# A fused attention and feed-forward kernel: the first phase's loads, early x tiles, small scalings, weight maxima and weight loads rearranged

## What was changed

Context tiles 0 to 10 are loaded in groups of four, four and three tiles, and 11 to 14 in pairs, each load covering one column block of all tiles of a group; x tiles 0 and 1 are loaded first, and their statistics, scaling and rounding stand ahead of the loop. For context tiles 8 to 31 the rounding add moves from VectorE to GpSimd. The five small operations of `x_factors` move from GpSimd to VectorE as three, and two small two-scalar scalings are written with a tensor as second operand. The weight maxima and sums move from VectorE to ScalarE (absolute value or square with an accumulated sum, so Wa and Wb get a root of a sum of squares, an upper bound of the maximum) and spread over steps 0 to 20. The weights of the preparation have two sets of buffers and are loaded two steps ahead. The per-row powers ahead of the second phase are done four tiles at a time.

```diff
-STAT, PREP = 9, 24
+PREP = 24
 X_RING, C_RING = 7, 11
 GROUPS, GROUP_ROWS, CHUNK = 16, 64, 8
 TABLE_STEPS = tuple(PER_BATCH * b - 11 for b in range(1, B))
 C_BEFORE_TURN = {b: PER_BATCH * b - 11 + C_EVICT if b else -1 for b in range(B)}
 W_TURN_AFTER = PREP - 3 + C_EVICT
+STAT_STEPS = 21
+C_GROUPS = ((0, 4), (4, 4), (8, 3))
+C_PAIRS = {11: 2, 12: 0, 13: 2, 14: 0}
+X_EARLY, NORM_COLS = 2, 4
+PREP_TILES = (25, 26, 27)
...
+        RAW_EARLY = [rings[1][:, 2], rings[1][:, 3], rings[2][:, 2]]
+        RAW_LATE = [XP[tile % X_RING] for tile in PREP_TILES]
+
+        def raw(kind, r):
+
+            if r % 2 == 0:
+                return RAW[kind]
+            return (RAW_EARLY if r < KB // 2 else RAW_LATE)[kind]
...
+        def maxima_of(j):
+            return [m for m in range(PER_BATCH, TILES)
+                    if j == (min(m - C_MAX + 1, -4) if m < 2 * PER_BATCH else m - C_MAX)]
+
+        def stats_of(j):
+            return [t for t in range(3 * KB) if t * STAT_STEPS // (3 * KB) == j]
...
+        def load_c_columns(eng, m, count, k, sig):
+
+            b, i = divmod(m, PER_BATCH)
+            at = m % C_RING
+            ring = (tern, wb_hi, wb_lo)[at // 4][:].rearrange("p e n -> p (e n)").bitcast(F32)
+            dst = ring[k::KB, (at % 4) * D:(at % 4 + count) * D].rearrange("p (r q) -> p r q", q=P)
+            src = c_columns[b, k][:, i * CHUNK:(i + count) * CHUNK]
+            eng.dma_start(dst, src).then_inc(sig.sem, 16)
...
-            for m in range(0, PER_BATCH, 2):
-                load_c(m)
+                count = C_PAIRS.get(m, 1)
+                if count == 0:
+                    return
+                after(sp, c_q, m + count - 1 - C_RING)
+                if count == 2:
+                    for k in range(KB):
+                        load_c_columns(sp, m, count, k, c_in[m % C_RING])
+                else:
+                    for r in range(CHUNK):
+                        load_c_rows(sp, m, r)
+
+            for n in range(X_EARLY):
+                sp.dma_start(XP[n], rows(x_rows, n)).then_inc(x_in[n].sem, 16)
+            for g, (first, count) in enumerate(C_GROUPS):
+                for k in range(KB // 2):
+                    load_c_columns(sp, first, count, k, c0_in[g])
...
             def load_prep(r):
-                if r == 0:
+                if r < 2:
                     sp.wait_ge(st_red.sem, st_red.at(3 * KB - 1))
                     sp.wait_ge(c_q.sem, c_q.at(TILES - 1))
                 else:
-                    sp.wait_ge(w_lo_set.sem, w_lo_set.at(r - 1))
-                    sp.wait_ge(w_tern.sem, w_tern.at(r - 1))
-                for kind, t in enumerate((W0, WA_RAW, WB_RAW)):
-                    sp.dma_start(weight_slot(t, kind), weight_tile(kind, r)).then_inc(wp_in.sem, 16)
+                    sp.wait_ge(w_lo_set.sem, w_lo_set.at(r - 2))
+                    sp.wait_ge(w_tern.sem, w_tern.at(r - 2))
+                if r == KB // 2 + 1:
+                    sp.wait_ge(x1_out.sem, x1_out.at(PREP_TILES[-1]))
+                    sp.wait_ge(e_sq.sem, e_sq.at(PREP_TILES[-1]))
+                for kind in range(3):
+                    sp.dma_start(weight_slot(raw(kind, r), kind), weight_tile(kind, r)).then_inc(wp_in[r % 2].sem, 16)
...
-            load_c(PER_BATCH)
+            for n in range(X_EARLY):
+                turn_x(n)
+            load_x(2)
+            load_x(3)
...
+                for t in stats_of(j + 1):
+                    load_stat(t)
...
+                for r in range(KB):
+                    late = 1 if r % 2 and r > KB // 2 else 2
+                    if j == PREP - late + r:
+                        load_prep(r)
...
-            def x_factors(n):
-
-                pool.wait_ge(x_am.sem, x_am.at(n, 2))
-                pool.tensor_scalar(xd[:], xsafe[:, n % 2], -AMP / FP8_MAX, 1.0, ALU.mult, ALU.mult).then_inc(x_d.sem, 1)
-                pool.wait_ge(x_d.sem, x_d.at(n, 1))
-                pool.tensor_scalar(xt1[:], xd[:], SPLIT7, 1.0, ALU.mult, ALU.mult).then_inc(x_d.sem, 1)
-                pool.wait_ge(x_d.sem, x_d.at(n, 2))
-                pool.tensor_tensor(xt2[:], xt1[:], xd[:], ALU.subtract).then_inc(x_d.sem, 1)
-                pool.wait_ge(x_d.sem, x_d.at(n, 3))
-                pool.tensor_tensor(xdh[:, n % 4], xt1[:], xt2[:], ALU.subtract).then_inc(x_d.sem, 1)
-                pool.wait_ge(x_d.sem, x_d.at(n, 4))
-                pool.tensor_tensor(xdl[:, n % 4], xd[:], xdh[:, n % 4], ALU.subtract).then_inc(x_d.sem, 1)
 
             def x_low(n):
...
             def c_round(m):
+                if m >= PER_BATCH:
+                    pool.wait_ge(c_s.sem, c_s.at(m))
+                    pool.tensor_tensor(C[m % C_RING], C[m % C_RING], CSTEP, ALU.add).then_inc(c_u.sem, 1)
                 pool.wait_ge(c_u.sem, c_u.at(m))
                 after(pool, c_fill, m - 2)
...
+            def row_norms(first, count):
+                cols = slice(first, first + count)
+                pool.wait_ge(e_sq.sem, e_sq.at(first + count - 1))
+                pool.tensor_scalar(ea[:, cols], row_tab[:, cols, 1], (1.0 + RMS_EPS) / D, RMS_EPS * LN_EPS, ALU.mult,
+                                   ALU.add).then_inc(g_pool.sem, 1)
+                pool.wait_ge(g_pool.sem, g_pool.at(first // NORM_COLS, 1))
+                pool.tensor_tensor(ec[:, cols], ea[:, cols], neg_half[:, cols], ALU.pow).then_inc(g_pool.sem, 1)
+                pool.wait_ge(e_max.sem, e_max.at(first + count - 1))
+                pool.tensor_tensor(eab[:, cols], row_ab[:, cols], half_pow[:, cols], ALU.pow).then_inc(g_pool.sem, 1)
...
+                if PREP <= j < PREP + TILES // NORM_COLS - 1:
+                    row_norms((j - PREP) * NORM_COLS, NORM_COLS)
+
+            row_norms(TILES - NORM_COLS, NORM_COLS)
...
-            for m in range(1, PER_BATCH, 2):
-                for r in range(CHUNK):
-                    load_c_rows(act, m, r)
-            act.wait_ge(const_in.sem, 48)
-            act.activation(gate[:], gate_in[:], ACT.Tanh).then_inc(gates.sem, 1)
-            act.activation(GSQ[:], gamma_b[:], ACT.Square).then_inc(gsq.sem, 1)
+            for g, (first, count) in enumerate(C_GROUPS):
+                for k in range(KB // 2, KB):
+                    load_c_columns(act, first, count, k, c0_in[g])
...
+            def weight_stat(t):
+                act.wait_ge(st_in[t % 2].sem, st_in[t % 2].at(t // 2))
+                act.activation(WST[t % 2][:], WST[t % 2][:], ACT.Abs if t < KB else ACT.Square,
+                               accum_out=wst[:, t:t + 1]).then_inc(st_red.sem, 1)
+
+            for n in range(X_EARLY):
+                centre(n)
+            for n in range(X_EARLY):
+                x_scale(n)
+            for n in range(X_EARLY):
+                x_high(n)
+            act.wait_ge(const_in.sem, 48)
+            act.activation(gate[:], gate_in[:], ACT.Tanh).then_inc(gates.sem, 1)
+            act.activation(GSQ[:], gamma_b[:], ACT.Square).then_inc(gsq.sem, 1)
...
+            def round_add(v, s, s_sig, u_sig, n):
                 dve.wait_ge(s_sig.sem, s_sig.at(n))
                 dve.tensor_tensor(v, v, s, ALU.add).then_inc(u_sig.sem, 1)
 
             def x_round_start(n):
                 after(dve, x_q, n - 1)
-                round_start(XC[n % 3][:], XSTEP, x_v, x_s, x_u, n)
+                round_step(XC[n % 3][:], XSTEP, x_v, x_s, n)
+                round_add(XC[n % 3][:], XSTEP, x_s, x_u, n)
 
             def c_round_start(m):
                 after(dve, c_q, m - 1)
-                round_start(C[m % C_RING], CSTEP, c_v, c_s, c_u, m)
+                round_step(C[m % C_RING], CSTEP, c_v, c_s, m)
+                if m < PER_BATCH:
+                    round_add(C[m % C_RING], CSTEP, c_s, c_u, m)
...
-                dve.tensor_scalar(xsafe[:, i], xam[:], xrstd[:, i:i + 1], ACT_EPS, ALU.mult, ALU.max).then_inc(x_am.sem, 1)
+                dve.scalar_tensor_tensor(out=xsafe[:, i], in0=xam[:], scalar=xrstd[:, i:i + 1], in1=eps8, op0=ALU.mult,
+                                         op1=ALU.max).then_inc(x_am.sem, 1)
                 dve.wait_ge(x_am.sem, x_am.at(n, 2))
                 dve.reciprocal(xrec[:], xsafe[:, i]).then_inc(x_am.sem, 1)
                 dve.wait_ge(x_am.sem, x_am.at(n, 3))
-                dve.tensor_scalar(xk[:, i], xrec[:], xrstd[:, i:i + 1], FP8_MAX, ALU.mult, ALU.mult).then_inc(x_k.sem, 1)
+                dve.scalar_tensor_tensor(out=xk[:, i], in0=xrec[:], scalar=xrstd[:, i:i + 1], in1=top8x, op0=ALU.mult,
+                                         op1=ALU.mult).then_inc(x_k.sem, 1)
+                x_factors(n)
+
+            def x_factors(n):
+                d, hi, lo = xsafe[:, n % 2], xdh[:, n % 4], xdl[:, n % 4]
+                dve.scalar_tensor_tensor(out=xt2[:], in0=d, scalar=SPLIT7, in1=d, op0=ALU.mult,
+                                         op1=ALU.subtract).then_inc(x_d.sem, 1)
+                dve.wait_ge(x_d.sem, x_d.at(n, 1))
```

(121 more changed lines are left out.)

48 lines of the change are left out of this document (24 added, 24 removed).

## What the kernel has to compute

```python
x = x + tanh(g_xattn[0]) * einsum(fp8_1x128(layernorm(x)), fp8_128x128(ctx))
x = x + tanh(g_ffn[0])   * ternary_linear(int8(rms_norm(layernorm(x)) * gamma), w0)
x = x + tanh(g_xattn[1]) * attention(q=layernorm(x), k=ctx, v=ctx)      # 8 heads
x = x + tanh(g_ffn[1])   * moe_top2(layernorm(x), router_w, Wa, Wb)     # 8 experts
```

## Baseline

| what | before |
|---|---|
| median of three runs | 2176.89 us |
| the profiled execution's own time, its span | 2178.21 us, 2176.4 us |
| busy in the span: TensorE, VectorE, ScalarE, GpSimd | 86%, 74%, 57%, 42% |
| busy in 100 to 200 us: the same engines | 89.40, 97.19, 73.23, 83.15 us |
| busy in 303 to 389 us (86 us): the same | 64.86, 84.06, 59.19, 68.19 us |
| busy in 471 to 486 us (15 us): the same | 11.77, 14.21, 9.86, 8.07 us |
| granted clock in 303 to 389, 389 to 441, 1000 to 1050 us | 0.92, 1.00, 1.00 |
| issue of one context load of 64 KB on the queue | 0.60 us |
| first operation of the second phase | 585.15 us |

### Profiler output for the unedited kernel

One profiled execution on the slowest core, in us unless ns is written; L12 is line 12 of the kernel. 1 busy time (PEld: TensorE's weight loads), 2 busy tenths in 40 slices (PEclk: granted clock), 3 DMA queues, 4 the chain that ended last, 5 costly groups with the idle time before them and its releaser, 6 DMA issues.

```text
span 2176.4 us, 26455 instructions
## 1 busy us (share of the span) xinstructions
PE 1881.9 (86%) x8968; PEld 845.8 (39%) x8968; DVE 1603.7 (74%) x2297; ACT 1247.6 (57%) x2011; POOL 909.7 (42%) x1290
## 2 busy tenths in 40 slices
PE   1398768967548999999999999999999999999997
PEld 0144334423213444444444444444444444444443
DVE  5899989997356777777777777677777777777761
ACT  2677657765145556556565656556655656565650
POOL 2687868763223333333333333333333333333320
PEclk9999889988768999999999999999999999999998
DMA  5465656667447888887888787888888787878781
GB/s 142 137 158 149 196 144 188 165 184 203 131 89 141 167 162 162 159 163 153 169 158 172 159 170 151 160 168 165 157 160 165 153 166 161 170 159 170 129 151 43
DMA packets 924743, 339.97 MB, mean 156 GB/s; under 512 B 850753, under 2 KB 899905, under 8 KB 924609
## 3 DMA queue, kind: packets, MB, share of 16 engines
q1 hardware_dynamic: 920000, 336.19, 72.2%
q10 hardware_dynamic: 4608, 2.10, 0.4%
HBM read 92.83 MB, written 33.55 MB: 58 GB/s over the span
## 4 chain that ended last, share of the span: by engine, by line
DVE 35%; issue 18%; ACT 18%; PE 11%; POOL 9%; DMA 5%; SPq 4%; POOLq 0%; ACTq 0%; DVEq 0%
ACT slot L704 8%; DVE tiny L1227 7%; DVE tiny L970 5%; POOL tiny L567 5%; ACT arena L696 5%; POOL tiny L565 3%; PE sc L809 3%; DMA slot<-slot 3%; SPq L280 3%; DVE slot L1231 3%; ACT tiny L690 2%; DVE arena L1239 2%; DVE slot L1214 2%; DMA probs<-slot 2%; ACT slot L718 2%
## 5 line engine op out<-in xcount | busy, mean ns | idle before, releaser
L1231 DVE SCALAR_TENSOR_TENSOR slot<-arena,tiny,slot 128x1024 f16<-128x1024 f32 x256 | 328.4, 1283 | 313.7 <-ACT slot L704 313.7
L866 PE MATMUL sc<-arena,slot 128*128 128x512 f16 x1536 | 376.9, 386 | 34.6 <-ACT arena L696 24.9
L704 ACT ACTIVATE slot<-arena,tiny 128x1024 f16<-128x1024 f32 x256 | 293.7, 1147 | 178.3 <-POOL tiny L567 164.8
L565 POOL TENSOR_SCALAR tiny<-tiny 128x1 f32<-128x1 f32 x256 | 98.9, 386 | 698.1 <-ACT arena L696 698.1
L1227 DVE TENSOR_REDUCE tiny<-sc 128x1 f32<-128x1024 f32 x256 | 306.3, 1206 | 16.9 <-PE sc L866 16.5
L696 ACT ACTIVATE arena<-sc,tiny,head_tab 128x1024 f32<-128x1024 f32 x256 | 308.4, 1205 | 8.6
L690 ACT ACTIVATE tiny<-tiny,head_tab 128x1 f32<-128x1 f32 x256 | 73.9, 289 | 353.0 <-DVE tiny L1227 353.0
L809 PE MATMUL sc<-probs,slot 128*128 128x512 f16 x768 | 184.4, 404 | 66.1 <-DMA slot<-slot 65.5
L866 PEld LDWEIGHTS sc<-arena,slot 128*128 128x128 f16 x1536 | 151.2, 99 | 224.0 <-ACT arena L696 30.7
L882 PE MATMUL accs<-probs,arena 128*128 128x512 f16 x512 | 195.0, 381 | 13.8 <-issue 13.5
L849 PE MATMUL accs<-wb_hi,slot 128*128 128x512 f16 x512 | 195.1, 381 | 8.3 <-DMA slot<-slot 8.3
(11 more groups left out here) (195 smaller groups left out, 3183.2 us busy)
## 6 DMA issues: line engine op xcount, KB each, us to landing
arena<-in_x SPq DMA_DIRECT2D x32, 512.0 KB, 3.5
x_scratch<-arena SPq DMA_DIRECT2D x32, 512.0 KB, 3.0
slot<-x_scratch SPq DMA_DIRECT2D x32, 512.0 KB, 4.0
slot<-in_ctx SPq DMA_DIRECT2D x32, 512.0 KB, 4.3
out<-arena SPq DMA_DIRECT2D x32, 512.0 KB, 3.4
slot<-in_L_ffn_weight SPq DMA_DIRECT2D x16, 512.0 KB, 3.9
slot<-in_L_ffn_Wa SPq DMA_DIRECT2D x16, 512.0 KB, 5.0
slot<-in_L_ffn_Wb SPq DMA_DIRECT2D x16, 512.0 KB, 5.5
```

Source lines behind the costliest of these rows:

```text
L704: act.activation(PH[c % 2], PF[c % 2], ACT.Identity, scale=rinv[c % 2][:]).then_inc(s_ph.sem, 1)
L866: mm = pe.matmul(sc[:, c % 2, h * HALF:(h + 1) * HALF], q[i][:, c * P:(c + 1) * P], k[j][:, h * HALF:(h + 1) * HALF], start=start, stop=stop)
L1231: dve.scalar_tensor_tensor(out=PL[c % 2], in0=PF[c % 2], scalar=rinv[c % 2][:], in1=PH[c % 2], op0=ALU.mult, op1=ALU.subtract).then_inc(s_ ...
```

## Forecast, written ahead of the run

Only the first phase changes, bound by VectorE while tiles flow and by transfers at the start, not TensorE. Savings of 23 + 33 + 18 + 8 = 82 us, a few given back for handovers, gave 2100 us, range 2070 to 2135.

## On the chip

The edit hardly moved the run time (-0.38%).

The kernel after takes 2170.51 us (median of 13 runs) against 2177.51 us before in the same series: a ratio of 0.9962, 95% interval [0.995, 0.9973]. It is faster, but by 7 us where 77 were forecast. Its profiled execution has a span of 2168.5 us, before 2176.4 us.

A forecast was written before the change was run, and what follows sets the result against it.

The forecast's parts named there:

- 22 steps: First phase, tile 0 to tile 22: each step falls from 14.5 us to 13.0 us, 33 us saved.
- The context add: First-phase steps: VectorE loses this add of 1.23 us in 24 of them.
- The weight maxima: First-phase steps: VectorE loses 24 x 1.21 us, 28 us in all.
- the rewritten scalings: First-phase steps: two small VectorE scalings of 0.71 us each lose about 0.5 us.
- The three factor operations: First-phase steps: VectorE gains three small operations of about 0.2 us each.
- The start: Kernel start to first finished x tile: ends near 97 us instead of 120.42 us, 23 us saved.
- The weights: First phase, tiles 23 to 31, 118 us before: loading two steps ahead saves 18 us.
- The end of the phase: Ahead of the second phase: two GpSimd powers of 5.45 us each mostly done earlier, some 8 us saved.
- The strongest rival named: First-phase loop: GpSimd add and ScalarE weight tile make 22 steps 17 us, not 14.5; 2190 us; slower had chance 0.03.

## Looking back

### Why the prediction was wrong

**Main cause.** VectorE and GpSimd block each other, and the time in which VectorE waits for GpSimd lies inside the durations of its own instructions. The prediction read a step of the first phase as a sum of VectorE's work, and that is the step that failed: it put this waiting at nothing. From the finish of x tile 0 to that of tile 22 there are 22 steps, forecast at 12 us of work and 13.0 us in all, 286 us together. They took 322.06 us, against 319.74 before. In a step of 14.5 us three VectorE instructions wait for GpSimd's large passes: the multiply on a context tile 1.8 us (it takes 2.23, free 0.43), the small scaling xk 1.35 (1.58, free 0.23) and the small scaling xsafe 0.54 (0.77, free 0.23). That is 3.7 us of waiting; the other 10.8 us are even less than the 12 forecast. In the kernel before, in a step of 13.59 us without weight maxima, xk and xsafe waited 2.0 us and the multiply not at all. With GpSimd's passes cut in half, and VectorE's instructions as they are, a step fell from 14.51 to 11.65 us, all of it in these three durations; the 22 steps took 291.10 us and the kernel 2117.8 us instead of 2170.5.

The terms of the sum, one by one. The context add was to save 1.23 us in 24 steps, 29.5 us; with it alone put back on VectorE the 22 steps took 316.94 us and the kernel 2163.2 us, so moving it to GpSimd cost 5.1 us. The weight maxima were to save 28 us and the rewritten scalings 0.5 us each a step, 22 us. With both moves between VectorE and GpSimd put back, so that the maxima's move and the new form remain, the 22 steps took 308.22 us: 11.5 us saved, 10.1 of them in a single step (29.35 to 19.24 us), where the queue had held the transposes of an x tile behind a weight load that waited for the maxima. Elsewhere the two maxima of a step, 2.33 us of work, had lengthened it by only 0.5 us, since they filled the time in which the scalings would have waited: xk took 1.58 us without them and 0.23 with them.

The three factor operations were to cost 0.6 us a step, 13.2 us, and their move cost 13.3: with them alone put back on GpSimd the 22 steps took 308.81 us and the kernel 2154.1 us. The size is right by luck. Their own work is 0.5 us of the 1.2 by which they lengthened a step; the rest is waiting. On GpSimd the five small operations had held its large x subtract back, to 2.6 us behind VectorE's x add, until the multiply was through; once they were gone it started 0.08 us behind the x add and the multiply waited. Of the three things put back one at a time (these, the add, and the order of ScalarE's weight passes), this one gave the most: the change without it is 24 us faster than the kernel before in the same series (2154.1 against 2178.2 us).

**The scalings.** The two small scalings, xsafe and xk (8 elements a row), were said to lose 0.5 us each when written with a second tensor as input. That was a misreading of the rows: 0.71 us is a mean over calls of 0.23 us and calls that wait for GpSimd (1.73 us for one of them). The new form, with both tensors in SBUF, waits as well: 1.14 and 0.90 us in the mean, and 0.24 and 0.28 with GpSimd's passes halved.

**The start.** It was said that tile 0 would be finished at 97 us, by 30 us of transfer and factors, eight context tiles of 5 us and one product of 10.5 us. These terms add up to 80.5 us, so 16.5 us of the 97 had no term. Tile 0 was finished at 121.88 us, before 120.42. The first context tile started at 46.19 us and not at 30. The first seven came every 4.65 us, as forecast, but the eighth 9.0 us after the seventh, with x work between them, and the product began at 95.54 us, another 12.5 us later. The product ended at 107.5 us, earlier than before (114.6), and the finish came 14.4 us behind it, because in VectorE's program it stands behind all the x and context work of its step. That queue was left out of the term. No run moved the finish forward, so this is read from the program and the trace; with GpSimd's passes halved tile 0 was finished 13.2 us earlier, so a part of the start is lost to GpSimd as well. The tiles prepared early did not pay either: with none prepared early the first context tile starts 16.5 us sooner and the kernel takes 2170.3 us, the same.

**The weights.** The working copies of the weights were forecast to come 18 us sooner, by loading them two steps ahead. The transfers of 6.5 us did leave the chain of waits. But only 6.5 of the 18 us came, because the diff also put ScalarE's passes over the weights behind the square of the finished tile, which waits for VectorE's finish; VectorE then sat idle for 2.35 and 0.66 us a step. The prediction put no price on this move. With the old order alone put back, tiles 22 to 31 took 108.13 us instead of 120.79 and the kernel 2157.3 us.

**The end of the phase.** From the last finish to the second phase 8 us were forecast and 8.9 came (17.72 to 8.82 us). This term was right, and it is most of the measured gain: 8.9 there and 6.5 at the weights, less 1.5 at the start and 2.3 in the steps, give 11.6 us at the second phase's first operation. The span of the profile fell by 7.9 us, the times by 7.0.

**The other side.** The strongest rival named was right in part (the add on GpSimd lengthens the loop: 5.1 us in 22 steps), with the wrong price: 17 us a step, where 14.51 were measured. Its 2190 us is the forecast of 2100 with 33 and 55 us put back, which keeps the 23 us of the start that its text gives up; with those it is 2211 us. It had 3% with an end that was slower than before; no room was left for the case that it merely eats the gain.

### What to carry to other kernels

Where VectorE and GpSimd both work on SBUF, price a move between them by the timeline of one step, with both engines' instructions side by side, and not by sums: look at which instruction of one starts under which of the other before and after. A small operation whose mean duration is several times that of its shortest calls holds a wait, and here rewriting it did not shorten it; work that stands where such a wait would be costs less than its duration, as the weight maxima did here (2.33 us of work, 0.5 us of step); and small work that looks like a burden on a helper engine can be what keeps its large passes out of the way. To size such waits, halve the helper's passes, leave all else as it is, and check that the shortened durations add up to the shortened step. In a program of fixed order an early result is worth nothing until its consumer's turn comes.

### What the runs showed of the hardware

A VectorE instruction of 8 elements a row took 1.58 us when it began under a GpSimd pass and ended with it, and 0.23 us otherwise; the form with two SBUF inputs and a per-row scalar is held up like the one with one input, by the same 1.58 us in both kernels. It also works the other way: GpSimd's addition on one column (L514) took 0.19 us with VectorE idle and 1.05 us when it started 0.17 us after VectorE's multiply with two SBUF inputs (L1182, 1.17 us). The finish of a tile, with one of its two inputs in PSUM, does not hold GpSimd up: the context add (L535) started 0.16 us behind it and took its usual 2.13 us.
